# The second feed-forward product in fp32 instead of three fp32r products

## The edit

`h` becomes one fp32 buffer for all six units and goes straight into the product; the six high and the six low copies of `h` per pair of tiles, and the split of the down weights, are gone with their buffers and semaphores. Each unit's three fp32r products into the same PSUM tile become one fp32 product. `h` is written without a wait for a free buffer. The product waits for `h` itself.

```diff
-PAD = 2
+PAD = 1
...
-        h = sb("h", [P, 2, TOK])
-        h_hi = sb("h_hi", [P, NU, TOK], F32R)
-        h_lo = sb("h_lo", [P, NU, TOK], F32R)
+        h = sb("h", [P, NU, TOK])
...
-        wd_hi = sb("wd_hi", [P, NU, L], F32R)
-        wd_lo = sb("wd_lo", [P, NU, L], F32R)
...
-            def h_low(i, pair, u):
-
-                pool.wait_ge(h_hi_ready, units(i, pair, u + 1))
-                nc.gpsimd.tensor_tensor(h_lo[:, u, :], h[:, u % 2, :], h_hi[:, u, :].bitcast(F32),
-                                        ALU.subtract).then_inc(h_lo_ready, 1)
...
-            def h_high(i, pair, u):
-                lo = P - REST if u == FULL else 0
-                act.wait_ge(h_ready, units(i, pair, u + 1 + PAD))
-                nc.scalar.activation(h_hi[lo:P, u, :], h[lo:P, u % 2, :], ACT.Copy).then_inc(h_hi_ready, 1)
...
-                if k == -1:
-                    act.wait_ge(wd_scaled, 1)
-                    nc.scalar.activation(wd_hi[:, :, :], wd[:, :, :], ACT.Copy).then_inc(wd_hi_ready, 1)
...
                 dve.wait_ge(silu_ready, units(i, pair, u + 1))
-
-                need(dve, h_lo_ready, i * (2 * FULL) + (pair // 2 * FULL + max(u - 1, 0)))
-                nc.vector.scalar_tensor_tensor(out=h[lo:P, u % 2, :], in0=unit_ps[lo:P, u % 2, at:at + TOK],
+                nc.vector.scalar_tensor_tensor(out=h[lo:P, u, :], in0=unit_ps[lo:P, u % 2, at:at + TOK],
...
-            def h_low_rest(i, pair):
-
-                dve.wait_ge(h_hi_ready, units(i, pair, NU))
-                nc.vector.tensor_tensor(h_lo[P - REST:P, FULL, :], h[P - REST:P, FULL % 2, :],
-                                        h_hi[P - REST:P, FULL, :].bitcast(F32), ALU.subtract
-                                        ).then_inc(h_rest_ready, 1)
...
                 if s == 0 and 0 in part and isinstance(i, int) and pair == 0:
-                    pe.wait_ge(wd_lo_ready, 2)
+                    pe.wait_ge(wd_scaled, 1)
                 for u in part:
-                    if s == 0 and u == part[0] and u < FULL:
-
-                        done = min(part[-1] + 1, FULL)
-                        pe.wait_ge(h_lo_ready, i * (2 * FULL) + (pair // 2 * FULL + done))
-                    if s == 0 and u == FULL:
-                        pe.wait_ge(h_rest_ready, i * 2 + (pair // 2 + 1))
-                    nc.tensor.matmul(dest, h_hi[:, u, sl], wd_hi[:, u, :], start=(u == 0), stop=False)
-                    nc.tensor.matmul(dest, h_hi[:, u, sl], wd_lo[:, u, :], start=False, stop=False)
-                    last = nc.tensor.matmul(dest, h_lo[:, u, sl], wd_hi[:, u, :], start=False, stop=(u == NU - 1))
+                    if s == 0 and u == part[0]:
+                        pe.wait_ge(h_ready, units(i, pair, part[-1] + 1 + PAD))
+                    last = nc.tensor.matmul(dest, h[:, u, sl], wd[:, u, :], start=(u == 0), stop=(u == NU - 1))
```

More of the change, by code:

```diff
@@ L142, in flamingo @@
         wgu_hi_ready, wgu_lo_ready = sem("wgu_hi_ready"), [sem(f"wgu_lo_ready{n}") for n in range(NU // 2)]
-        wd_s_ready, wd_scaled, wd_hi_ready, wd_lo_ready = (
-            sem("wd_s_ready"), sem("wd_scaled"), sem("wd_hi_ready"), sem("wd_lo_ready"))
+        wd_s_ready, wd_scaled = sem("wd_s_ready"), sem("wd_scaled")
         centered1, centered2 = sem("centered1"), sem("centered2")
@@ L157, in flamingo @@
         unit_done, silu_ready = sem("unit_done"), sem("silu_ready")
-        h_ready, h_hi_ready, h_lo_ready, h_rest_ready = (
-            sem("h_ready"), sem("h_hi_ready"), sem("h_lo_ready"), sem("h_rest_ready"))
+        h_ready = sem("h_ready")
         down_done, res_ready = sem("down_done"), sem("res_ready")
@@ L210, in gate_up_low @@
                               ).then_inc(wgu_lo_ready[u // 2], 1)
[L212 to L217, removed]
         def steps(run):
@@ L371, in run @@
                     skip_terms(i, k + 2)
-                    if ffn:
-                        h_low(i, pair, 0)
                     add_skip(i, k + 1)
@@ L380, in run @@
                     if ffn:
-                        h_low(i, pair, 1)
                         products(i, k + 2, 0)
-                        h_low(i, pair, 2)
-                    if once and k == 2:
-                        down_low(pool, nc.gpsimd, 1)
                 elif k >= 0:
-                    if ffn:
-                        h_low(i, pair, 3)
                     products(i, k + 1, 1)
-                    if ffn:
-                        h_low(i, pair, 4)
                     skip_terms(i, k + 2)
@@ L538, in run @@
                     copy_vT(i, k + 2)
-                    h_high(i, pair, 0)
                     silu(i, pair, 1)
                     kv_high(i, k + 1, 1)
-                    h_high(i, pair, 1)
                     silu(i, pair, 2)
                     center2(i, k)
-                    h_high(i, pair, 2)
                     silu(i, pair, 3)
                     normalize2(i, k)
-                    h_high(i, pair, 3)
                 elif ffn:
-                    h_high(i, pair, 4)
                     copy_vT(i, k + 2)
@@ L554, in run @@
                     times_bias(i, k + 2)
-                    h_high(i, pair, 5)
                     kv_high(i, k + 1, 1)
@@ L569, in _ @@
             nc.vector.memset(wd[:, FULL, :], 0.0).then_inc(zero_ready, 1)
-            nc.vector.memset(h_hi[0:P - REST, FULL, :].bitcast(F32), 0.0).then_inc(h_ready, 1)
+            nc.vector.memset(h[0:P - REST, FULL, :], 0.0).then_inc(h_ready, 1)
             for s in range(2):
                 nc.vector.memset(res[:, s, :], 0.0).then_inc(res_free[s], 16)
-            nc.vector.memset(h_lo[0:P - REST, FULL, :].bitcast(F32), 0.0).then_inc(h_ready, 1)
             def statistics(i, k, which, src, step):
@@ L714, in run @@
                         gate_up_low(dve, nc.vector, 4)
-                        down_low(dve, nc.vector, 0)
                 if not ffn:
@@ L734, in run @@
                     if ffn:
-                        h_low_rest(i, pair)
                         kv_low(i, k + 1, 0)
```

## The computation

```python
x = x + tanh(g_xattn) * xattn(layernorm(x), k, bias, ctx, ctx, 8)   # long convolution, heads mixed
x = x + tanh(g_ffn) * ffn(layernorm(x), ...)

def ffn(xf, gate_w, up_w, down_w, gate_s, up_s, down_s):   # 2048 tokens, 256 -> 704 -> 256, fp32
    g = einsum('th,ih->ti', xf, gate_w) * gate_s
    u = einsum('th,ih->ti', xf, up_w) * up_s
    hdn = silu(g) * u
    return einsum('ti,hi->th', hdn, down_w) * down_s       # the product that the diff touches
```

## The kernel as it stood

| | us |
|---|---|
| median of 3 runs (lowest, highest) | 243.27 (243.23, 244.94) |
| span of the profiled execution | 241.0 |
| PE, DVE, POOL, ACT busy in it | 211.7, 201.9, 200.3, 129.7 |

### Profiler output for the unedited kernel

The page is one execution under the profiler, slowest core; times in us unless marked ns, Lnnn a source line. Parts: engine busy times, 40 slices in busy tenths (PEclk is TensorE's granted clock), DMA queues, the critical chain, the costliest instruction groups (busy, mean ns, idle before and its releaser), DMA issues.

```text
span 241.0 us, 4434 instructions
## 1 busy us (share of the span) xinstructions
PE 211.7 (88%) x1372; PEld 187.8 (78%) x1372; DVE 201.9 (84%) x375; ACT 129.7 (54%) x259; POOL 200.3 (83%) x170
## 2 busy tenths in 40 slices
PE   1679867996998998899988998899898998899895
PEld 1657745995978887799878887898788887799795
DVE  4699997997798989978998899989998898887332
ACT  3445753855565763477365754476365654262361
POOL 4988999799999998899899997999899996781050
PEclk9999998999999999999999999999999999999999
DMA  5940202020030203020120203020210001000101
GB/s 183 381 168 0 87 0 91 1 90 0 6 126 3 87 1 131 3 89 0 52 82 15 76 0 131 0 87 0 87 44 0 0 0 46 1 1 3 44 0 44
DMA packets 5936, 13.02 MB, mean 54 GB/s; under 512 B 736, under 2 KB 3744, under 8 KB 5792
## 3 DMA queue, kind: packets, MB, share of 16 engines
q1 hardware_dynamic: 5920, 12.82, 15.3%
HBM read 10.72 MB, written 2.10 MB: 53 GB/s over the span
## 4 chain that ended last, share of the span: by engine, by line
POOL 52%; issue 21%; PE 12%; DVE 7%; ACT 5%; DMA 1%; POOLq 1%; ACTq 0%
POOL kv L315 17%; POOL h_lo L346 8%; POOL xs L340 7%; POOL rstd L304 7%; POOL T_lo L323 5%; POOL vbc L332 5%; DVE kv_lo L610 2%; PE unit_ps L757 2%; PE unit_ps L759 2%; PE unit_ps L758 2%; ACT kv_hi L461 1%; DVE v L592 1%; DVE z L619 1%; DVE wd L685 1%; DMA ins<-packed 1%
## 5 line engine op out<-in xcount | busy, mean ns | idle before, releaser
L315 POOL TENSOR_TENSOR kv<-vT,ins 128x1024 f32<-128x1024 f32 x32 | 76.1, 2377 | 0.4 <-ACT vT L454 0.4
L610 DVE TENSOR_TENSOR kv_lo<-kv,kv_hi 128x1024 fp32r<-128x1024 f32 x32 | 55.1, 1723 | 1.1
L757 PE MATMUL unit_ps<-xT_hi,wgu_hi 128*128 128x256 f32 x176 | 52.3, 297 | 0.9 <-DVE xT_lo L654 0.9
L346 POOL TENSOR_TENSOR h_lo<-h,h_hi 128x256 fp32r<-128x256 f32 x40 | 37.9, 950 | 14.5 <-ACT h_hi L491 14.5
L759 PE MATMUL unit_ps<-xT_hi,wgu_lo 128*128 128x256 f32 x176 | 49.4, 281 | 0.0
L758 PE MATMUL unit_ps<-xT_lo,wgu_hi 128*128 128x256 f32 x176 | 49.3, 280 | 0.0
L619 DVE TENSOR_TENSOR z<-conv,ins 128x1024 f32<-128x1024 f32 x32 | 38.9, 1216 | 3.8 <-PE conv L759 3.8
L757 PE MATMUL conv<-kv_hi,T_hi 128*128 128x512 f32 x96 | 40.6, 423 | 1.6 <-DVE kv_lo L610 1.6
L759 PE MATMUL conv<-kv_hi,T_lo 128*128 128x512 f32 x96 | 38.8, 404 | 0.0
L758 PE MATMUL conv<-kv_lo,T_hi 128*128 128x512 f32 x96 | 38.7, 403 | 0.0
L304 POOL TENSOR_TENSOR rstd<-var_eps,minus_half 128x1 f32<-128x1 f32 x32 | 26.2, 821 | 14.2 <-DVE var_eps L584 13.5
(11 more groups left out here) (79 smaller groups left out, 420.4 us busy)
## 6 DMA issues: line engine op xcount, KB each, us to landing
ins<-packed SPq DMA_DIRECT2D x15, 514.0 KB, 3.2
out<-res SPq DMA_DIRECT2D x16, 128.0 KB, 1.7
wgu<-gate_up SPq DMA_DIRECT2D x1, 1408.0 KB, 9.6
wd<-down SPq DMA_DIRECT2D x1, 640.0 KB, 5.6
ins<-packed SPq DMA_DIRECT2D x1, 386.0 KB, 3.3
ins<-packed SPq DMA_DIRECT2D x1, 128.0 KB, 2.2
wd_s<-down_s SPq DMA_DIRECT2D x1, 128.0 KB, 6.4
wd<-down SPq DMA_DIRECT2D x1, 64.0 KB, 6.0
```

The lines of the kernel that those rows point to most:

```text
L315: nc.gpsimd.tensor_tensor(by_ibj(kv[:, m, :]), over_j(vT[:, k % 2, m * P:(m + 1) * P]), c_T(k, m).rearrange("p (b j) -> p b j", j=NH).unsq ...
L346: nc.gpsimd.tensor_tensor(h_lo[:, u, :], h[:, u % 2, :], h_hi[:, u, :].bitcast(F32), ALU.subtract).then_inc(h_lo_ready, 1)
L610: nc.vector.tensor_tensor(kv_lo[:, k % 2, m, :], kv[:, m, :], kv_hi[:, k % 2, m, :].bitcast(F32), ALU.subtract).then_inc(kv_lo_ready, 1)
L757: nc.tensor.matmul(dest, w_hi, a_hi, start=first, stop=False)
```

## On the chip

Change in run time: +2.0%.

| | before | after |
|---|---|---|
| median, us (lowest, highest) | 243.88 (243.23, 244.94), 4 runs | 248.82 (248.16, 250.4), 4 runs |
| span of the profiled execution | 241.0 | 248.7 (its own time 250.4) |
| one pass over a pair of tiles | 26.74 | 27.58 |

The ratio is 1.020, with a 95% interval of 1.015 to 1.026: slower, by about 2%. The pass is the mean distance of the `res` additions (the last step of a pair of tiles, on VectorE) over four passes ((174.27 - 67.31) / 4 and (179.05 - 68.73) / 4). The two spans are 7.7 us apart. 1.4 us of that had arrived at the first `res`, 4.3 us came in the five passes to the sixth pair (0.84 us or a little more each), and 2.1 us with the last two pairs. The profiled execution is the slowest of the four; between the medians lie 4.9 us.

The account below looks back on a forecast made before the run. It took PE, GpSimd and VectorE as nearly full, stopping each other in turn, the chain of waits mostly over GpSimd (52%). Terms: 243.3 - 4.2 + 0.8 - 1.3 = 238.6 us; predicted 238.5 us, range 233 to 244.

Parts of the forecast that it names:

- An fp32 product of 256 columns costs 0.43 us against 3 x 0.12: TensorE, down product: each unit and tile goes from 0.36 to 0.43 us, twelve per pair, +0.84 us per pair.
- the sum: Whole kernel: 0.4 + 0.6 + 0.4 - 0.84, about 0.6 us saved per pair; 243.3 - 4.2 + 0.8 - 1.3 = 238.6 us.
- GpSimd falls to about 20 us in a pass and stops pacing: GpSimd, steady loop: five h_lo subtractions of 5.0 us per pair go, leaving some 20 us of work in 26.7.
- TensorE's waits on the low part of h (0.4 us) and on the normalized rows xn (0.6 us) go: TensorE, each pass: the 0.4 us h_lo wait goes with its instruction; the 0.6 us xn wait should mostly go.
- The wait on z (0.8 us) halves, because VectorE and GpSimd get slack: TensorE, each pass: the 0.8 us wait on z may halve, saving 0.4 us, as VectorE and GpSimd get slack.
- The strongest way to be slower: Steady loop: PE already paces, waits only move; 8 x 0.84 us arrive, 247 to about 250 us; slower by over 1%: 0.14.
- Dropping the split of the down weights: Early in the kernel: without the split of the down weights, 1 to 1.5 us come back.
- The last pair was to pay 0.84 us: Last pair of tiles: GpSimd is nearly idle there, so it pays 0.84 us without return.

## Looking back

### Why the prediction was wrong

It forecast 238.5 us, 2% faster; the kernel took 248.8 us, 2% slower (ratio 1.020, 1.015 to 1.026).

**The main cause.** GpSimd multiplies the operand of the convolution, `kv`, in instructions of 2.15 us. The removed subtractions (`h_lo`, the low part of `h`) had kept two of these per pair of tiles behind VectorE's work. Without them they start just ahead of two VectorE instructions with both inputs in SBUF, and these end only after kv has ended: `kv_lo`, the subtraction that gives the low part of kv, took 2.96 instead of 1.22 us, the first addition of the halves of `z`, from which TensorE sums the heads, 2.12 instead of 0.82 us. Two waits that hold the kv products back, with nothing else changed, brought the kernel from 248.8 to 238.2 us, and one pass over a pair of tiles from 27.58 to 25.85 us. The other cause is the price of the fp32 product, 0.68 to 0.70 us a pass: with three fp32r products in its place (on the rounded operands, without the low parts) the kernel took 242.9 us, and 233.0 us with the two waits as well.

These runs split the pass: 26.74 us before, 25.15 with the split removed, three fp32r products and kv held back (1.59 less), 25.85 with the fp32 product in their place (0.70 more), 27.58 without the two waits (1.73 more). Taken in the other order the two prices are 0.68 and 1.75. The 1.73 are what the two waits give back. With them two of the three additions of `z` in a pass are free (0.69 us each), also the one that already stood behind a kv product in the kernel before (1.62 us); the third took 1.39 us, about as in all the kernels.

Of the page titled "SBUF — State Buffer" in the Trainium skill, section "Who interferes with whom", the rule is that a VectorE instruction with two SBUF inputs contends with a GpSimd instruction that reads SBUF, that the lock is exclusive, and that the order of issue decides which of the two is blocked. The trace agrees: the blocked `kv_lo` ended 1.09 us after kv, the addition 0.55 us after it. Its companion, that one with a single SBUF input outside the 2-port modes does not contend, agrees too: the product of the convolution (in PSUM) with the context took 1.21 to 1.23 us in the loops of all kernels, also at 135.58 us in the kernel before, where it started inside a kv that ran from 134.25 to 136.41.

Step by step:

- *An fp32 product of 256 columns costs 0.43 us against 3 x 0.12.* Right for the product. In the chain after, six in a row take 2.59 us, which is 0.43 each:

```profile
149.22 2.59 PE unit_ps L831 x12
151.81 0.23 PE conv L702
```

  A pass paid 0.68 to 0.70 us for the twelve, against the 0.84 of the sum. The page "FP8 and Floating Point Precision" of the Trainium skill, section "TensorE Precision Notes", says that true fp32 takes four passes through the array. By an estimate from that page, four of an fp32r product's 0.12 us would be 0.48; 0.43 was measured.
- *GpSimd falls to about 20 us in a pass and stops pacing.* Right: 18.8 us in 27, and 7% of the chain of waits instead of 52%.
- *TensorE's waits on the low part of h (0.4 us) and on the normalized rows xn (0.6 us) go.* Right: neither is in the pass after.
- *The wait on z (0.8 us) halves, because VectorE and GpSimd get slack.* This is the step that failed. It rose to 2.4 us. The step assumed that a less busy GpSimd would hold VectorE up less; what counts is when its long instruction starts, and the removal moved it. VectorE's busy time rose by 7.1 us while it lost ten instructions. Once the kv products were held back this wait was 0.8 us, not the 0.4 of the sum, and the total 238.2 us.
- *The sum.* That this total lay at the forecast is luck. The forecast was for the kernel without the two waits, and with them the terms of the sum (waits of 0.4 and 0.6 gone, z at 0.8, 0.84 added) give a pass of 26.6 us, where 25.85 was measured. The sum took TensorE's busy time as fixed. With the split removed and three fp32r products kept, it fell from 25.0 to 24.6 us in a pass with the same number of products; why it did was not looked into.
- *The strongest way to be slower: TensorE already paces the loop, its waits only move to another place, and 8 x 0.84 us arrive, about 247 to 250 us.* The number came out, and waits did move, from the low part of h and xn to z. The reason did not: with all split work kept and only the fp32 product put in, the kernel took 244.5 us and the pass stayed at 26.71 us (26.74 before), so TensorE did not pace before. The fp32 product was nearly free by itself (+1 us) and cost 6 us (242.9 to 248.8) once the split was gone.

The removal of the split by itself, with the same TensorE work, gave 242.9 us: next to nothing, though it took 5.0 us of subtractions a pass off the engine with 52% of the chain. With the kv products held back it became 233.0 us, while the same two waits in the kernel before gave 243.5 us, no gain. So what the removal freed had gone into VectorE's waits.

Two small terms stay open. Dropping the split of the down weights was to return 1 to 1.5 us early on. With the split gone and three fp32r products the first `res` was written at 67.04 us against 67.31, but the blocked instructions stand ahead of it too (a `kv_lo` of 3.21 us at 51.24); with the kv products held back as well it came at 65.02 us. No run took the weights' split away alone. The last pair was to pay 0.84 us; the last two together cost 2.1 us in the trace. With all split work kept and the fp32 product put in, the last `res` came 1.3 us later than before, all of it behind the sixth pair.

Not tried: whether a different place for the kv products in GpSimd's order gets more than the two waits do.

### What to carry to other kernels

Before work is taken off GpSimd, look at what its next long instruction will start ahead of: an instruction of VectorE with two SBUF inputs that started 0.3 us behind a 2.15 us product was held for the rest of it, and the waiting shows up as busy time of VectorE. A wait that puts the engine with slack behind the one on the chain can gain more (10.6 us here) than the work that was removed (1 us by itself). A price that is free while the time is lost elsewhere (1 us here) comes due when that loss is removed (6 us), so cost both halves of a change together and each alone.

### What the runs showed of the hardware that was not expected

The blocked time counts as busy: in one pass of the kernel after, `kv_lo` of one shape lasted 1.22, 1.69, 2.35 and 2.96 us, according to what GpSimd had started before. A lead of 0.02 us was enough, as far as starts on GpSimd can be read that finely: with a kv product started at 133.95 us and the addition at 133.97 us, the addition took 2.69 instead of 0.69 us.
